# The first projections of a post-norm attention block, cut into five pieces instead of three

## The chip, the cores and the metric

The kernel runs on the 8 cores of one Trainium2 chip. Each core has a matrix engine (TensorE, PE in the profile, with its weight loads as PEld), three engines for elementwise work (VectorE or DVE, ScalarE or ACT, GpSimd or POOL) and SyncE (SP), which issues transfers. The engines run their own instruction streams in order and meet through semaphores. The time is the device time of the slowest core, in microseconds (us), as the median of three runs.

## The reference

The input x has 4 sequences of 1024 tokens with 128 features. The block is attention without a mask with 16 heads of 8 features, a residual and a normalisation, then a mixture of 8 experts of which each token takes 2, a second residual and a second normalisation:

```python
qkv = einsum('bse,ef->bsf', x, w_qkv)          # split into q, k, v, 16 heads of 8
scores = einsum('bhsd,bhtd->bhst', q, k) * scale
out = einsum('bhst,bhtd->bhsd', softmax(scores), v)
x = layernorm(x + out @ w_out)
probs = softmax(x @ router_w.T); weights, indices = top_k(probs, 2)
h = silu(x @ w13_gate[e]) * (x @ w13_up[e]); y[e] = h @ w2[e]
x = layernorm(x + sum over the 2 chosen e of weight * y[e])
```

## The kernel before, in words

Two cores share a sequence. Each core computes 512 tokens of its own (OWN), in two groups of 256 (G), against all 1024 keys (S); a PSUM bank holds 512 columns (BANK). x lies transposed in `xT_sb`, the core's own tokens first, and arrives in two halves of 512 columns. No product runs across cores.

**Rows of Q and K.** Scores are computed in a rounded float format at the speed of one pass, so each number of Q and K is held as a rounded high part and a low part (the remainder), and a head takes 32 rows of `QX` and `KX`: three row terms for each of 8 features (high by high, low by high, high by low) and rows for the shift by the row maximum. `QX` and `KX` have four depths of four heads each.

- The heads at depth 0 are made first and directly: `w_rows_sb` holds their weight columns three times, so that a projection (`project`, L441) puts out all three copies. `lift_first` (L731) lets ScalarE compute minus the rounded part for the rows that need it, and `lay_first` (L853) lets VectorE add that to the projection and write the rows. The list `FIRST` (L283) says what is projected into which bank: Q's 512 own columns into `psO`, K's first 512 into `psM`, K's last 512 into half of `wide[1]`. All three are projected at once (L448). Semaphore `first_laid` counts the lays.
- The other depths come later, in five late projections (`project_late`, L527): Q, K's first half, K's second half, and V in two halves, through `psO` and `psM`. ScalarE copies each twice (`read_late`), GpSimd forms the low part, and transfers on the queues of SP and ACT spread the row terms into `QX` and `KX` (`lay_rows`, L300).

**Order of the work.** The attention runs over 64 entries: 2 groups by 8 pairs of heads by 4 steps. For each entry there is a product for maxima (`score_max`, L464: 128 queries by 512 keys by 2 heads, into one of three double banks `wide`), reduced by VectorE (`find_max`), and, 8 entries later (AHEAD), a product for scores (`score`), whose exponential ScalarE takes and which TensorE multiplies with V (`times_v`). The loop on each engine is written out by step n from -8; step n does the scores of entry n and the maxima of entry n + 8. Late projections stand behind the products for maxima 1, 2, 3, 5 and 6 (LATE_AT). The product for maxima 2 is the first that uses K's second half; product 8 is the first that uses a later depth, and it waits for the transfers of both row sets (`k_rows_in`, `q_rows_in`). Two groups of filler products (`idle_products`) stand behind products 8 and 9.

**Waits around the change.** Product 0 waits for `first_laid` at 2, product 2 for 3. On VectorE the lay of K's second half stands behind the first maximum. `psM` serves many users in turn; `take_misc` (L523) makes each wait for the last reader of the former, and the list starts with the lay out of `psM`:

```python
misc_reader = [(first_laid, 2)]
```

The late projection of K's first half is the first that calls it. Behind the attention come the output projection, the routing and 16 steps of the experts; none of that is touched.

Of the kernel before, what the change touches and what calls it, by code (L numbers as in the profile page):

```python
# [18 lines left out]
F32 = mybir.dt.float32  # L19
BF16 = mybir.dt.bfloat16  # L20
F32R = mybir.dt.float32r
U32 = mybir.dt.uint32
ALU = mybir.AluOpType
ACT = mybir.ActivationFunctionType
# [3 lines left out]
P = 128  # L28
B, S, E = 4, 1024, 128
H, D = 16, 8  # L30
OWN = B * S // CORES
BANK = 512
GROUPS = 2
G = OWN // GROUPS
# [26 lines left out]
AHEAD = 8  # L61
# [24 lines left out]
def slot_of(pair):  # L86

    return (0, 2, 2, 0)[pair % 4], pair // 2
# [46 lines left out]
def buffer_of(kind, n):  # L135

    return (FILL_OF[kind, n] + BUFFERS - 1) % BUFFERS
# [13 lines left out]
def pair_turned_at(n):  # L151
    return [pg for pg in range(PGS) if turn_step(pg) == n]
# [8 lines left out]
def post_ln_block(nc, head_rows, xT, xres, w_qkv, w_out, router_t, w13, w2, out):  # L161
    share_scratch = nc.dram_tensor("share_scratch", (GROUPS, NX * GT, P), F32).ap()

    with ExitStack() as ctx:
        def sb(name, shape, dt=F32):
            return ctx.enter_context(nc.sbuf_tensor(name, shape, dt))

        def bank(name, columns=BANK):
            return ctx.enter_context(nc.psum_tensor(name, [P, columns], F32))

        def sem(name):
            return ctx.enter_context(nc.semaphore(name))
# [6 lines left out]
        w_qk_sb = sb("w_qk_sb", [P, 2, E])  # L179
        w_rows_sb = sb("w_rows_sb", [P, 2, P])  # L180
        w_v_sb = sb("w_v_sb", [P, E])
        lift = sb("lift", [P, 3, BANK], F32R)
        late_x = sb("late_x", [P, LATE_PARTS, BANK])
        wout_sb = sb("wout_sb", [P, E])
        router_sb = sb("router_sb", [P, NX])
# [9 lines left out]
        QX = sb("QX", [P, DEPTH, OWN], F32R)  # L195
        KX = sb("KX", [P, DEPTH, S], F32R)
# [34 lines left out]
        xT_sb = early.enter_context(nc.sbuf_tensor("xT_sb", [P, S], F32))  # L231
# [8 lines left out]
        wide = [bank(f"wide{i}", 2 * BANK) for i in range(BUFFERS)]  # L240
        psO = bank("psO")
        psM = bank("psM")
# [6 lines left out]
        x_in = [sem(f"x_in{i}") for i in range(2)]  # L249
# [6 lines left out]
        projected, lifted, first_laid = sem("projected"), sem("lifted"), sem("first_laid")  # L256
# [23 lines left out]
        out_ready, out_stored = sem("out_ready"), sem("out_stored")  # L280


        FIRST = [(QX[:, 0, :], psO[:, :], 0, 0), (KX[:, 0, 0:BANK], psM[:, :], 1, 0), (KX[:, 0, BANK:S], wide[1][:, 0:BANK], 1, 1)]  # L283

        def late_bank(j):
            return (psO, psM, psO, psO, psM)[j]
# [6 lines left out]
        def signs(kind):  # L293

            first = 0 if kind == "q" else 2
            return signs_sb[:, first:first + 1], signs_sb[:, first + 1:first + 2]
# [143 lines left out]
        def _(pe):  # L440
            def project(i):  # L441

                _, target, which, half = FIRST[i]
                pe.wait_ge(x_in[half], 16)
                nc.tensor.matmul(target, w_rows_sb[:, which, :], xT_sb[:, half * BANK:(half + 1) * BANK],  # L445
                                 start=True, stop=True).then_inc(projected, 1)

            for i in range(len(FIRST)):  # L448
                pe.wait_ge(rows_spread, FIRST[i][2] + 1)
                project(i)  # L450

# [5 lines left out]
            def buffer_free(kind, n):  # L457

                former = fill_before(kind, n)
                if former is not None:  # L460
                    pe.wait_ge(exp_done if former[0] == "scores" else max_done, former[1] + 1)

            def score_max(m):

                pg, v = divmod(m, UNITS)
                g, pair = divmod(pg, PAIRS)
                half, tile = divmod(v, GT)
                slot, at = slot_of(pair)
                for i, (first, last) in enumerate(ROW_GROUPS):
                    if (g, v) == (0, 0) and pair % 2 == 0 and at == first:  # L470
                        pe.wait_ge(k_rows_in[i], TERMS * 16)
                        pe.wait_ge(q_rows_in[i], TERMS * 16)
                if pg == 0 and tile == 0:
                    pe.wait_ge(first_laid, 2 + half)
                buffer_free("maxima", m)
                target = wide[buffer_of("maxima", m)]
                for head in range(2):
                    rows = slice((slot + head) * SLOT, (slot + head + 1) * SLOT)
                    token = g * G + tile * P
                    last = nc.tensor.matmul(target[:, head * BANK:(head + 1) * BANK], QX[rows, at, token:token + P],  # L480
                                            KX[rows, at, half * BANK:(half + 1) * BANK], start=True, stop=True)
                last.then_inc(keys_scored, 1)
# [35 lines left out]
                last.then_inc(pv_done, 1)  # L518


            misc_reader = [(first_laid, 2)]

            def take_misc(reader, count):  # L523
                if misc_reader:
# [134 lines left out]
            for n in range(-AHEAD, ENTRIES + LAG):  # L659
                if 0 <= n < ENTRIES:  # L660
                    score(n)
                if n + AHEAD < ENTRIES:
                    score_max(n + AHEAD)
                if n + AHEAD in LATE_AT:
                    project_late(LATE_AT.index(n + AHEAD))
                if n == IDLE_FROM:
                    pe.wait_ge(zero_ready, 1)
                    pe.wait_ge(late_read, len(LATE))
                if IDLE_FROM <= n < LAG:
                    idle_products(IDLE_STEP, psO[:, 0:G])  # L670
                if n >= LAG:
                    times_v(n - LAG)
                for pg in pair_turned_at(n):
                    if pg == 0:
                        pe.wait_ge(ident_ready, 1)
                    turn_max(pg)
                if PER_QUAD < n < ENTRIES - PER_QUAD and n % PER_QUAD == TURN_OUT or n == LAST_TURN:
                    turn_out(n // PER_QUAD - 1)
                if n == AT_TURN:
                    turn_att(0)  # L680
                if n == AT_PROJECT:
                    project_out(0)
                if n == AT_X1:
                    turn_x1(0)
                if n == AT_ROUTE:
                    route(0)
                if n == AT_SHARES:
                    turn_shares(0)
                if n == ENTRIES - 1:
                    gate(0)  # L690
                if n == ENTRIES:
                    up(0)
# [25 lines left out]
        def _(act):  # L718
# [6 lines left out]
            for which in range(2):  # L725
                rows = w_rows_sb[:, which, :].rearrange("p (s r) -> p s r", r=STRIDE)
# [3 lines left out]
            def lift_first(i):  # L730

                if i == 0:
                    act.wait_ge(signs_in, 16)
                act.wait_ge(projected, i + 1)
                scale, bias = signs("q" if i == 0 else "k")
                nc.scalar.activation(lift[:, i, :], FIRST[i][1], ACT.Identity, scale=scale, bias=bias).then_inc(lifted, 1)

            def read_late(j):

# [54 lines left out]

            for i in range(len(FIRST)):
                lift_first(i)
# [52 lines left out]
        def _(dve):  # L849
# [2 lines left out]

            def lay_first(i):  # L853

                rows, source, _, _ = FIRST[i]
                dve.wait_ge(lifted, i + 1)
                nc.vector.tensor_tensor(rows, source, lift[:, i, :].bitcast(F32), ALU.add).then_inc(first_laid, 1)  # L857

            nc.vector.memset(QX[:, 1:DEPTH, :].rearrange("p a t -> p (a t)").bitcast(F32), 0.0).then_inc(q_cleared, 1)
            for i in range(2):  # L860
                lay_first(i)

            def find_max(m):
# [129 lines left out]
            for n in range(-AHEAD, ENTRIES):  # L993
                m = n + AHEAD
                if m < ENTRIES:
                    find_max(m)
                    if m == 0:
                        lay_first(2)
                    if m % UNITS == UNITS - 1:
                        join_max(m // UNITS)  # L1000
                if PER_QUAD < n < ENTRIES - PER_QUAD and n % PER_QUAD == TURN_OUT:
                    normalize(n // PER_QUAD - 1)
                if n == AT_PROJECT:
                    residual(0)
                for t in range(GT):
                    if n == AT_PROJECT + 1 + t:
                        residual_statistics(0, t)
                if n == AT_PROJECT + 1 + GT:
                    moments(0)
                if n == AT_PROJECT + 2 + GT:  # L1010
                    add_eps(0)
                if n == AT_X1 - 1:
                    inverse_root(0)
                    norm1(0)
                if n == AT_X1:
                    keep_x1T()
                if n == AT_ROUTE:
                    rank_logits(0)
                    mark_taken(0)
                    share(0)  # L1020
                if n == LAST_TURN:
                    normalize(n // PER_QUAD - 1)
                if n == AT_SHARES:
                    keep_shares()
# [107 lines left out]
```

## Time and profile before

| what | value |
|---|---|
| median of three runs | 157.11 us (156.71 to 157.39) |
| the profiled execution | 156.82 us |
| its span on the slowest core (core 4) | 155.0 us |
| spans of the eight cores | 154.3 to 155.0 us |
| TensorE busy (core 4) | 141.9 us, 92% |
| VectorE busy | 119.9 us, 77% |
| ScalarE busy | 99.5 us, 64% |
| GpSimd busy | 25.7 us, 17% |
| first product for maxima on core 4 | at 10.17 us |

Busy shares are means over the whole span. The first tenth of it looks different from the rest: until 4.79 us TensorE does nothing, because weights and x are still on their way, and until about 21 us the engines hand each other single pieces of work. Times in a timeline count from the start of the span of that core. A row merges neighbouring instructions of one kind: `x2` after a row means two records. An fp32 product appears as two records. The name in square brackets is what ended the engine's idle time.

### The profile page before, as it was taken

Reading aid. Unit: us, or ns where it says so; the run is one execution under the profiler, and the core shown is the slowest. Engines: PE = TensorE matmul, PEld = TensorE weight load, DVE = VectorE, ACT = ScalarE, POOL = GpSimd, SP = SyncE. Lnnn points to the kernel's source line nnn. Section 1 sums busy time; section 2 is a strip of 40 time slices with the busy share of each in tenths; the row PEclk is TensorE's granted clock in tenths of the full one; section 3 lists DMA queues with packets and bytes.
Section 4 is the critical chain, followed back from the end, with each engine's and each line's share of the span. In section 5 each row is a group of like instructions: output and inputs, shape, how many; then the busy total and the mean of one; then the engine's idle time right before and its main releaser. Section 6 shows DMA issues by size and latency. Waiting matters only on the chain.

```text
span 155.0 us, 4277 instructions; the slowest of 8 cores (154.3 to 155.0 us)
## 1 busy us (share of the span) xinstructions
PE 141.9 (92%) x1776; PEld 98.2 (63%) x1776; DVE 119.9 (77%) x215; ACT 99.5 (64%) x149; POOL 25.7 (17%) x36
## 2 busy tenths in 40 slices
PE   0788979999999999999999999999999999999960
PEld 0332646555665655665655666576899999999850
DVE  4059989998989989989999999762079895466763
ACT  3345458898898898888888788878732672323100
POOL 8913600330330232030000001010001100001010
PEclk9999999999999999999999999999999999999996
DMA  4581357364164400000000000000640002700000
GB/s 101 117 171 34 87 133 154 97 165 104 32 160 106 102 7 0 5 1 5 0 5 1 4 3 5 0 5 2 82 193 0 6 0 30 243 4 0 0 34 34
DMA packets 6290, 8.64 MB, mean 56 GB/s; under 512 B 992, under 2 KB 3776, under 8 KB 6272
## 3 DMA queue, kind: packets, MB, share of 16 engines
q1 hardware_dynamic: 5888, 7.99, 20.9%
q10 hardware_dynamic: 384, 0.40, 1.1%
q8 instruction: 14, 0.23, 0.6%
q14 instruction: 4, 0.03, 0.1%
HBM read 6.30 MB, written 0.28 MB: 42 GB/s over the span
## 4 chain that ended last, share of the span: by engine, by line
PE 71%; issue 11%; ACT 8%; DMA 4%; DVE 3%; POOL 1%; POOLq 0%; DVEq 0%; ACTq 0%
PE psO L515 19%; PE wide L499 12%; PE wide L480 10%; ACT probs L759 5%; PE psO L655 5%; PE wide L614 5%; PE wide L616 4%; PE wide L615 4%; DMA w_qk_sb<-w_qkv 2%; PE psM L556 2%; DMA KX<-k_parts 2%; PE psM L550 1%; PE psO L445 1%; PE psM L445 1%; PE psO L455 1%
## 5 line engine op out<-in xcount | busy, mean ns | idle before, releaser
L867 DVE TENSOR_REDUCE maxima<-wide 128x2 f32<-128x1024 f32 x64 | 77.4, 1221 | 5.6 <-PE wide L480 4.4
L759 ACT ACTIVATE probs<-wide 128x1024 f32<-128x1024 f32 x64 | 65.3, 1022 | 11.3 <-PE wide L499 9.4
L515 PE MATMUL psO<-probs,VX 128*32 128x128 f32 x1024 | 41.2, 279 | 0.1
L480 PE MATMUL wide<-KX,QX 32*128 32x512 f32 x128 | 31.7, 493 | 2.8 <-DVE KX L857 1.1
L515 PEld LDWEIGHTS psO<-probs,VX 128*32 128x32 f32 x1024 | 24.1, 109 | 13.7 <-issue 11.1
L499 PE MATMUL wide<-QX,KX 32*128 32x256 f32 x256 | 32.1, 328 | 0.0
L499 PEld LDWEIGHTS wide<-QX,KX 32*128 32x128 f32 x256 | 18.9, 183 | 10.9 <-issue 8.9
L827 ACT ACTIVATE silu_sb<-wide 128x512 f32<-128x512 f32 x16 | 9.6, 598 | 17.2 <-PE wide L616 17.1
L614 PE MATMUL wide<-x1T_hi,w_hi 128*128 128x256 f32 x64 | 20.6, 322 | 0.0
L616 PE MATMUL wide<-x1T_hi,w_lo 128*128 128x256 f32 x64 | 18.1, 283 | 0.0
L615 PE MATMUL wide<-x1T_lo,w_hi 128*128 128x256 f32 x64 | 18.1, 283 | 0.0
L480 PEld LDWEIGHTS wide<-KX,QX 32*128 32x128 f32 x128 | 11.8, 181 | 10.0 <-ACT probs L759 3.0
L416 POOL TENSOR_TENSOR w_lo<-w_in,w_hi 128x512 fp32r<-128x512 f32 x8 | 10.2, 1274 | 39.8 <-ACT w_hi L753 39.8
L1030 DVE TENSOR_TENSOR silu_sb<-wide,silu_sb 128x512 f32<-128x512 f32 x16 | 10.9, 689 | 7.5 <-PE wide L616 7.5
L655 PE MATMUL psO<-hT,w_sb 128*128 128x256 f32 x60 | 14.9, 378 | 0.0
L422 POOL TENSOR_TENSOR var<-moment,minus_half 128x2 f32<-128x2 f32 x4 | 2.8, 695 | 67.0 <-DVE moment L915 67.0
L614 PEld LDWEIGHTS wide<-x1T_hi,w_hi 128*128 128x128 f32 x64 | 12.2, 190 | 0.9 <-issue 0.6
L615 PEld LDWEIGHTS wide<-x1T_lo,w_hi 128*128 128x128 f32 x64 | 12.2, 191 | 0.2
L616 PEld LDWEIGHTS wide<-x1T_hi,w_lo 128*128 128x128 f32 x64 | 12.2, 190 | 0.0
L655 PEld LDWEIGHTS psO<-hT,w_sb 128*128 128x128 f32 x60 | 10.4, 190 | 1.0
L1039 DVE TENSOR_TENSOR hT<-silu_sb,share_in 128x512 f32<-128x512 f32 x16 | 11.1, 705 | 0.0
L445 PE MATMUL psO<-xT_sb,w_rows_sb 128*128 128x512 f32 x2 | 2.1, 1142 | 4.8 <-ACT w_rows_sb L727 4.8
(118 smaller groups left out, 108.3 us busy)
## 6 DMA issues: line engine op xcount, KB each, us to landing
w_in<-w SPq DMA_DIRECT2D x8, 256.0 KB, 3.3
share_in<-share_scratch SPq DMA_DIRECT2D x2, 768.0 KB, 7.3
w_sb<-w SPq DMA_DIRECT2D x8, 128.0 KB, 4.4
KX<-k_parts SPq DMA_DIRECT2D x3, 256.0 KB, 4.5
xT_sb<-xT SPq DMA_DIRECT2D x2, 256.0 KB, 3.4
share_in<-share_scratch SPq DMA_DIRECT2D x2, 256.0 KB, 4.8
QX<-q_parts SPq DMA_DIRECT2D x3, 128.0 KB, 2.4
KX<-k_parts ACTq DMA_DIRECT2D x2, 128.0 KB, 2.6
```

The lines of the kernel that those rows point to most:

```text
L416: nc.gpsimd.tensor_tensor(w13_lo[:, e, :], w13_in[:, e % WBUF, :], w13_hi[:, e, :].bitcast(F32), ALU.subtract).then_inc(w_split, 1)
L480: last = nc.tensor.matmul(target[:, head * BANK:(head + 1) * BANK], QX[rows, at, token:token + P], KX[rows, at, half * BANK:(half + 1) * B ...
L499: last = nc.tensor.matmul(target[:, head * BANK + k * G:head * BANK + (k + 1) * G], KX[rows, at, keys], QX[rows, at, g * G:(g + 1) * G], s ...
L515: last = nc.tensor.matmul(psO[at:at + VCOLS, pg % 2 * P:(pg % 2 + 1) * P], VX[:, j * KT + k, 2 * pair + head, :], probs[:, n % PBUF, head ...
L614: nc.tensor.matmul(target, high, high_t, start=True, stop=False)
L615: nc.tensor.matmul(target, high, low_t, start=False, stop=False)
L616: return nc.tensor.matmul(target, low, high_t, start=False, stop=True)
L655: last = nc.tensor.matmul(y_bank, w2_sb[:, e, blk, :], hT[:, f % HBUF, blk, :], start=False, stop=(f in (NX - 1, STEPS - 2) and blk == BLO ...
L759: nc.scalar.activation(probs[:, n % PBUF].rearrange("p h t -> p (h t)"), wide[buffer_of("scores", n)][:, :], ACT.Exp, scale=SCALE).then_in ...
L867: nc.vector.tensor_reduce(maxima[:, pg % 2, half, :, tile], wide[buffer_of("maxima", m)][:, :].rearrange("p (h k) -> p h k", h=2), AX_X, A ...
L1030: nc.vector.tensor_tensor(silu, psB[f % BUFFERS][:, BANK:2 * BANK].rearrange("p (b t) -> p b t", b=BLOCKS), silu, ALU.mult).then_inc(up_us ...
L1039: nc.vector.tensor_tensor(hT[:, f % HBUF], silu_sb[:, f % SILUS], share_in[:, g, e, :].unsqueeze(1).to_broadcast([P, BLOCKS, G]), ALU.mult ...
```

## The change

`FIRST` now has five entries instead of three, each with its first and last column. Q's rows are first projected for the 256 tokens of the first group only (into half of `psO`). K's first half is projected in two quarters, into half of `psM` and into half of the second bank of `wide[0]`. K's second half is as before. The fifth entry is Q's second group, into half of `psM`.

TensorE projects the first four at once, and the fifth behind the first product for maxima (step n = -8). ScalarE lifts all five in order ahead of its loop. VectorE does three lays ahead of its loop, the fourth (K's second half) behind the first maximum and the fifth (Q's second group) behind the second.

The waits follow: product 0 waits for three lays, product 2 for four, and the first user of `psM` after them, the late projection of K's first half, waits for all five. `lift` grows from three to five blocks.

```diff
--- before.py
+++ after.py
@@ -179,7 +179,7 @@
         w_qk_sb = sb("w_qk_sb", [P, 2, E])
         w_rows_sb = sb("w_rows_sb", [P, 2, P])
         w_v_sb = sb("w_v_sb", [P, E])
-        lift = sb("lift", [P, 3, BANK], F32R)
+        lift = sb("lift", [P, 5, BANK], F32R)
         late_x = sb("late_x", [P, LATE_PARTS, BANK])
         wout_sb = sb("wout_sb", [P, E])
         router_sb = sb("router_sb", [P, NX])
@@ -280,7 +280,8 @@
         out_ready, out_stored = sem("out_ready"), sem("out_stored")
 
 
-        FIRST = [(QX[:, 0, :], psO[:, :], 0, 0), (KX[:, 0, 0:BANK], psM[:, :], 1, 0), (KX[:, 0, BANK:S], wide[1][:, 0:BANK], 1, 1)]
+        FIRST = [(QX[:, 0, 0:G], psO[:, 0:G], 0, 0, G), (KX[:, 0, 0:G], psM[:, 0:G], 1, 0, G), (KX[:, 0, G:BANK], wide[0][:, BANK:BANK + G], 1, G, BANK),
+                 (KX[:, 0, BANK:S], wide[1][:, 0:BANK], 1, BANK, S), (QX[:, 0, G:OWN], psM[:, 0:G], 0, G, OWN)]
 
         def late_bank(j):
             return (psO, psM, psO, psO, psM)[j]
@@ -440,12 +441,11 @@
         def _(pe):
             def project(i):
 
-                _, target, which, half = FIRST[i]
-                pe.wait_ge(x_in[half], 16)
-                nc.tensor.matmul(target, w_rows_sb[:, which, :], xT_sb[:, half * BANK:(half + 1) * BANK],
-                                 start=True, stop=True).then_inc(projected, 1)
-
-            for i in range(len(FIRST)):
+                _, target, which, first, last = FIRST[i]
+                pe.wait_ge(x_in[first // BANK], 16)
+                nc.tensor.matmul(target, w_rows_sb[:, which, :], xT_sb[:, first:last], start=True, stop=True).then_inc(projected, 1)
+
+            for i in range(len(FIRST) - 1):
                 pe.wait_ge(rows_spread, FIRST[i][2] + 1)
                 project(i)
 
@@ -471,7 +471,7 @@
                         pe.wait_ge(k_rows_in[i], TERMS * 16)
                         pe.wait_ge(q_rows_in[i], TERMS * 16)
                 if pg == 0 and tile == 0:
-                    pe.wait_ge(first_laid, 2 + half)
+                    pe.wait_ge(first_laid, 3 + half)
                 buffer_free("maxima", m)
                 target = wide[buffer_of("maxima", m)]
                 for head in range(2):
@@ -518,7 +518,7 @@
                 last.then_inc(pv_done, 1)
 
 
-            misc_reader = [(first_laid, 2)]
+            misc_reader = [(first_laid, 5)]
 
             def take_misc(reader, count):
                 if misc_reader:
@@ -661,6 +661,8 @@
                     score(n)
                 if n + AHEAD < ENTRIES:
                     score_max(n + AHEAD)
+                if n == -AHEAD:
+                    project(len(FIRST) - 1)
                 if n + AHEAD in LATE_AT:
                     project_late(LATE_AT.index(n + AHEAD))
                 if n == IDLE_FROM:
@@ -732,8 +734,9 @@
                 if i == 0:
                     act.wait_ge(signs_in, 16)
                 act.wait_ge(projected, i + 1)
-                scale, bias = signs("q" if i == 0 else "k")
-                nc.scalar.activation(lift[:, i, :], FIRST[i][1], ACT.Identity, scale=scale, bias=bias).then_inc(lifted, 1)
+                _, source, which, first, last = FIRST[i]
+                scale, bias = signs("qk"[which])
+                nc.scalar.activation(lift[:, i, 0:last - first], source, ACT.Identity, scale=scale, bias=bias).then_inc(lifted, 1)
 
             def read_late(j):
 
@@ -852,12 +855,12 @@
 
             def lay_first(i):
 
-                rows, source, _, _ = FIRST[i]
+                rows, source, _, first, last = FIRST[i]
                 dve.wait_ge(lifted, i + 1)
-                nc.vector.tensor_tensor(rows, source, lift[:, i, :].bitcast(F32), ALU.add).then_inc(first_laid, 1)
+                nc.vector.tensor_tensor(rows, source, lift[:, i, 0:last - first].bitcast(F32), ALU.add).then_inc(first_laid, 1)
 
             nc.vector.memset(QX[:, 1:DEPTH, :].rearrange("p a t -> p (a t)").bitcast(F32), 0.0).then_inc(q_cleared, 1)
-            for i in range(2):
+            for i in range(3):
                 lay_first(i)
 
             def find_max(m):
@@ -994,8 +997,8 @@
                 m = n + AHEAD
                 if m < ENTRIES:
                     find_max(m)
-                    if m == 0:
-                        lay_first(2)
+                    if m < 2:
+                        lay_first(3 + m)
                     if m % UNITS == UNITS - 1:
                         join_max(m // UNITS)
                 if PER_QUAD < n < ENTRIES - PER_QUAD and n % PER_QUAD == TURN_OUT:
```

## Rows read from the trace of the kernel before

**Rows 1.** Every core: span and mean granted TensorE clock.

```profile
core 4: 155.0 us, clock 0.991
core 5: 154.6 us, clock 0.991
core 6: 154.9 us, clock 0.995
```

**Rows 2.** Chain of waits, core 4: start us, us, what.

```profile
8.62 0.79 ACT lift L736
...
18.20 2.67 DMA KX<-k_parts
...
20.91 0.49 PE wide L480
```

**Rows 3.** Timeline, core 4: start us, us, engine, line, operation [idle before, releaser].

```profile
4.41 0.34 SPq L327 DMA_DIRECT2D xT_sb<-xT  x1
...
4.79 2.08 PE L445 MATMUL psO<-xT_sb,w_rows_sb 128*128 128x512 f32 x2 [4.79 <-ACT w_rows_sb L727]
...
7.78 0.29 PEld L445 LDWEIGHTS wide<-xT_sb,w_rows_sb 128*128 128x128 f32 x1 [0.78 <-issue]
...
8.37 1.29 PE L445 MATMUL wide<-xT_sb,w_rows_sb 128*128 128x512 f32 x2
...
10.17 0.73 PE L480 MATMUL wide<-KX,QX 32*128 32x512 f32 x4 [0.51 <-DVE KX L857]
10.71 1.23 DVE L867 TENSOR_REDUCE maxima<-wide 128x2 f32<-128x1024 f32 x1 [0.60 <-PE wide L480]
...
11.85 0.68 DVE L857 TENSOR_TENSOR KX<-wide,lift 128x512 fp32r<-128x512 f32 x1
...
12.45 3.47 DVE L867 TENSOR_REDUCE maxima<-wide 128x2 f32<-128x1024 f32 x3
...
12.59 0.50 PE L480 MATMUL wide<-KX,QX 32*128 32x512 f32 x2 [0.63 <-DVE KX L857]
...
13.02 1.12 PE L543 MATMUL psM<-xT_sb,w_qk_sb 128*128 128x512 f32 x2
```

**Rows 4.** Timeline, core 5.

```profile
4.49 2.07 PE L445 MATMUL psO<-xT_sb,w_rows_sb 128*128 128x512 f32 x2 [4.49 <-ACT w_rows_sb L727]
...
7.21 0.34 PEld L445 LDWEIGHTS wide<-xT_sb,w_rows_sb 128*128 128x128 f32 x1 [0.52 <-issue]
...
8.06 1.19 PE L445 MATMUL wide<-xT_sb,w_rows_sb 128*128 128x512 f32 x2
...
9.86 0.73 PE L480 MATMUL wide<-KX,QX 32*128 32x512 f32 x4 [0.61 <-DVE KX L857]
...
20.48 0.49 PE L480 MATMUL wide<-KX,QX 32*128 32x512 f32 x2 [0.78 <-DMA KX<-k_parts]
```

**Rows 5.** Timeline, core 6.

```profile
7.78 0.29 PEld L445 LDWEIGHTS wide<-xT_sb,w_rows_sb 128*128 128x128 f32 x1 [0.75 <-issue]
...
8.39 1.89 PE L445 MATMUL wide<-xT_sb,w_rows_sb 128*128 128x512 f32 x2
...
10.21 0.73 PE L480 MATMUL wide<-KX,QX 32*128 32x512 f32 x4
...
20.95 0.50 PE L480 MATMUL wide<-KX,QX 32*128 32x512 f32 x2 [0.90 <-DMA KX<-k_parts]
```

**Rows 6.** Readers of xT_sb, core 4: duration ns min/median/max, first and last start us.

```profile
L541 PE MATMUL psO<-w_v_sb,xT_sb x8: 275/275/377, 16.9 to 17.8; 128*128 128x128 f32 x8
...
L445 PE MATMUL psM<-xT_sb,w_rows_sb x2: 1061/1061/1061, 6.7 to 7.5; 128*128 128x512 f32 x2
...
L445 PE MATMUL wide<-xT_sb,w_rows_sb x2: 593/728/864, 8.4 to 9.1; 128*128 128x512 f32 x2
```

**Rows 7.** Page, part 6: DMA issues, count, KB each, us to landing.

```profile
xT_sb<-xT SPq DMA_DIRECT2D x2, 256.0 KB, 3.4
```

**Rows 8.** Groups by form, core 4: busy us, mean ns, idle before.

```profile
L930 DVE TENSOR_TENSOR res_sb<-psM,xres_sb 128x256 f32<-128x256 f32 x2 | 0.8, 424 | 0.6 <-PE psM L572 0.6
```

## The prediction

> **What bounds the kernel now.** I read the cores first, since the slowest sets the time, then the chain of waits, then the timeline of the first 21 us, where every edited instruction lies. The profiled execution took 156.82 us, 1.8 more than its longest span [rows 1]; it lies 0.29 under the median of the runs, 157.11.
>
> The chain shows the reader that the start is one string: lift, row, first product, and at its end the last row terms of K, a transfer of 2.67 us that lands at 20.87 and releases the ninth product for maxima (m8) at 20.91 [rows 2]. What follows is the same everywhere: span less the start of m8 is 134.1 on core 4, 154.6 - 20.48 = 134.1 on core 5 and 154.9 - 20.95 = 134.0 on core 6 [rows 1, 2, 4, 5]. So the question is only how the change moves m8 on each core.
>
> Backwards from m8: it needs K's row terms, which come from the late projections of K's two halves, k0 and k1. From k0's start to m8 it is 20.91 - 13.02 = 7.89 us on core 4 [rows 2, 3], of matmuls in a row, two ScalarE copies, one GpSimd subtraction and the transfer, none of which is edited. k0 follows m2, m2 waits for the lay of K's second half (11.85 to 12.53), and that stands on VectorE behind the first maximum, which starts at 10.71 [rows 3].
>
> **The change, part by part.** I call the new projections p0 (Q's 256 columns), p1 and p2 (K's quarters), p3 (K's second half, 512) and p4 (Q's other 256).
>
> *TensorE, before the first product m0.* A 512-column projection is two records; from psO's to wide's start it is 8.37 - 4.79 = 3.58 = 0.16 + 2 x 1.71 [rows 3], so 1.71 each, half of it per record, with 0.16 before the first column and 0.21 behind the last (a record lasts 1.061 [rows 6]). In wide a record of the same shape took 0.593 [rows 6]: the first projections run at the lower clock level, 1.2 GHz, and the rise falls inside wide's first record. That one, 0.864, lies between the two: less 0.21 it is 0.65, of which 0.45 at the lower level (0.85 a record) and 0.20 at the upper (0.43), so the clock rises at 8.37 + 0.45 = 8.8 on core 4. By its length of 1.19 the rise is near 8.4 on core 5 [rows 4]; on core 6 the whole 1.89 is at the lower level [rows 5], so the rise is after 10.
>
> p0 to p2 are 768 columns, 1.5 x 1.71 = 2.56. A 256-column record was not run in this kernel at the lower level. Lowest it streams for 0.43; highest the load of the weights (0.34 [rows 4]) comes on top, 0.77, times six records 2.0 us more. Eight records of 128 columns start within 0.9 us [rows 6], 0.13 each, though they too load weights each time; I take 0.43 and keep the upper end for a rival.
>
> p3 needs x's second half. It is issued at 4.41 [rows 3] and takes 3.4 [rows 7], so 7.8; wide's weights are loaded at 7.78 on cores 4 and 6, at 7.21 on core 5 [rows 3 to 5]. That costs nothing now, because the array is busy until 8.37. With 256 columns gone it would be free at 4.79 + 0.16 + 2.56 = 7.51, so on core 4 it waits until 7.78, streams from 7.94, does half at the lower level by 8.8 and the rest in 0.43: 9.23. On core 5: from 4.49 + 2.72 = 7.21 to 8.4 at the lower level (0.70 of it), rest 0.26: 8.66. On core 6: 7.94 + 1.71 = 9.65.
>
> *Lifts and lays ahead of m0.* Lift on 512 columns takes 0.79 [rows 2]. For 256, from half (0.39) to all of it; I take 0.56. A VectorE addition of 128x256 from PSUM took 0.424 [rows 8], a lay of 512 0.68 [rows 3]; I take 0.42, bounds 0.34 and 0.68. Third lay's end on core 4: 7.51 + 0.21 + 0.03 + 0.56 + 0.03 + 0.42 = 8.76, hidden behind p3's 9.23; with a lift of 0.79 it is 8.99, still hidden. On core 5 it is 8.46, before 8.66.
>
> So p3, which stands ahead of m0 in TensorE's queue, sets m0. m0 starts at 9.23 for 10.17 (0.94 earlier) on core 4, 8.66 for 9.86 (1.20) on core 5, 9.65 for 10.21 (0.56) on core 6 [rows 3 to 5]. The first maximum follows 0.54 later as now.
>
> *Between the first maximum and k0: the new wait.* p4 goes to psM, so k0, which uses psM, now waits for the fifth lay instead of the second, and VectorE does that lay only behind the second maximum. From the first maximum's start M: the lay of K's second half at M + 1.14, second maximum at M + 1.74 (10.71, 11.85, 12.45 [rows 3]), the Q lay again 1.14 later at M + 2.88, done at M + 3.30, k0 0.06 later at M + 3.36. Today k0 starts at M + 2.31 (13.02). So k0 comes 1.05 us later after M; with the bounds of the lay 0.97 to 1.31. Queued behind k0 on TensorE are m3, k1, m4 and all that K's rows wait for; on VectorE the third maximum is 0.42 later, but it has its product (m2, at M + 1.9) and is not last. p4 itself, 0.43 at the upper level, its lift on ScalarE and the late Q projection fill the time while m2 waits for VectorE anyway; without that cover they would cost about 1 us. SP's and POOL's queues get no new entry, and what stands in them before m8 waits for the late projections as now.
>
> *Sum* of delay less gain: core 4 1.05 - 0.94 = +0.11, core 5 1.05 - 1.20 = -0.15, core 6 1.05 - 0.56 = +0.49. Spans become 155.1, 154.45 and 155.4 [rows 1]. The slowest core moves from 155.0 to 155.4: +0.4 in an execution whose late clock falls on a core with a late second half, less where it doesn't. I take +0.35 on the median: 157.45.
>
> The first rise of the clock is thus the largest unknown: now m0 waits for the lay of K's first half, which is projected before the rise; afterwards it waits for p3, which runs across it. The Trainium skill ("TensorE: Matmul & The Clock Gate", Part 1) says that the throttled level is the default, that activity releases it, and that the moment varies from run to run with the phase at which the kernel starts. The three cores' rises agree with that; by this rule another run puts the late rise on another core, and the slowest of eight meets it more often than one core does.
>
> **The rivals.**
>
> *A, the pause isn't decisive:* K's terms have slack, and the gain arrives whole. For it: VectorE has work all through 10.71 to 15.9 [rows 3]. Against: m8's releaser is the transfer on all three cores, on 5 and 6 after TensorE had stood idle for 0.78 and 0.90 [rows 2, 4, 5]. Then the slowest core is core 6 at 154.9 - 0.56 = 154.3: 156.4; with an early rise everywhere 155.9.
>
> *B, slower: m0 doesn't move* because p3 holds it. Price: the delay of 1.05 stays whole, 158.15. It decides from a gain under 0.26 on the slowest core, that is m0 at 9.95 or later on core 6: x's second half at 8.1 under the lower level, or 0.05 us of unhidden weights on each of the six short records. For it: core 6 is already 0.56 away. Against: 7.78 is the latest load of the three cores, and the 128-column records hide theirs.
>
> *C, slower: the new pause on TensorE* (m2 done, k0 not yet allowed, 3.36 - 2.31 = 1.05 us) lowers the clock. Each K projection would take 1.71 for 0.85, both 1.7 more: 159.2. Against: pauses of 0.51 and 0.63 stand there now and the mean granted clock is 0.991 to 0.995 [rows 1, 3]. The skill's section "A second HAM failure mode: psum-queue depth-cycling" on the same page tells of short idle spells between groups of matmuls after which the clock fell again and again; by it the time would be this 159.2, and the present pauses don't bear it out.
>
> **How the numbers follow.** Forecast 0.73 (its own range 156.9 to 157.9), A 0.10, B 0.12, C 0.05. Range 156.6 to 158.2, which takes in half of A and B and leaves C out. About 0.5%, 0.79 us, is what a measurement of this kernel can tell from no change. Faster by more: the better part of A and a little of the forecast, 0.07. Slower by more: B, C and little of the forecast's end, 0.16. Within: 0.77.
>
> **What would show it.** Right: the first maximum at 9.2 to 10.3, 0.5 to 1.2 earlier by core; a short lay after the second maximum; k0 released by it, 3.3 to 3.4 after M; m8 still released by K's transfer, 0 to 0.5 later than now on most cores; 134.1 behind it. Wrong: k0 without a wait on VectorE or m8 released by something else (A), m0 at 9.95 or later on the slow core (B), projections of K of twice the length (C), or another distance from m8 to the end.

## The result, and the profile after

Over the executions in which no core or die ended late, 5 of the 20 with the change and 17 of the 20 before, the change made the kernel slower by half a per cent: the ratio to the kernel before is 1.0048, 95% interval 1.0028 to 1.0067, which is 0.75 us (0.44 to 1.05) on 157. Over all twenty the median is 160.79 us (157.04 to 164.85) against 157.04 (156.71 to 162.51), so most executions of the changed kernel lose far more than that. The profiled execution, one of the five, took 157.52 us with a longest span of 155.7.

The cores of the changed kernel, span and mean granted clock, to be held against [rows 1]:

```profile
core 3: 154.2 us, clock 1.000
core 4: 155.7 us, clock 0.993
core 5: 154.2 us, clock 1.000
...
core 7: 154.0 us, clock 0.990
```

The spread is new: 154.0 to 155.7, where it was 154.3 to 155.0. Three of these four are faster than any core before, and the fourth, which sets the time, is slower.

The chain of waits on that core 4 (start us, us, what) answers to [rows 2]:

```profile
4.51 3.47 DMA xT_sb<-xT
...
8.12 2.04 PE wide L446 x2
10.16 0.45 PE wide L480 x2
...
10.64 1.22 DVE maxima L870
11.86 0.60 DVE KX L860
12.46 1.13 DVE maxima L870
13.59 0.34 DVE QX L860
...
13.98 1.13 PE psM L543 x2
...
19.16 2.45 DMA KX<-k_parts
...
21.65 0.50 PE wide L480 x2
```

The reader is to see two things. Ahead of the first product (10.16) the chain no longer runs through a lift and a lay, but through x's second half (4.51, 3.47 us) and the half projection p3 in `wide` (8.12, 2.04 us). Behind the first maximum it runs through three more pieces of VectorE (lay, second maximum, lay) before k0 may start at 13.98. Then it is as before: 2.45 us of transfer, m8 at 21.65, and 155.7 - 21.65 = 134.05 to the end.

The same core's timeline, and below it core 5's, whose clock rises early; they answer to [rows 3] and [rows 4]:

```profile
6.22 0.56 ACT L739 ACTIVATE lift<-psO,signs_sb 128x256 fp32r<-128x256 f32 x1 [1.20 <-PE psO L446]
...
6.77 1.06 PE L446 MATMUL wide<-xT_sb,w_rows_sb 128*128 128x256 f32 x2
...
8.09 0.50 PEld L446 LDWEIGHTS wide<-xT_sb,w_rows_sb 128*128 128x128 f32 x2 [0.98 <-issue]
8.12 2.04 PE L446 MATMUL wide<-xT_sb,w_rows_sb 128*128 128x512 f32 x2 [0.29 <-DMA xT_sb<-xT]
...
13.51 0.41 DVE L860 TENSOR_TENSOR QX<-psM,lift 128x256 fp32r<-128x256 f32 x1
...
13.98 1.13 PE L543 MATMUL psM<-xT_sb,w_qk_sb 128*128 128x512 f32 x2 [0.84 <-DVE QX L860]
```

```profile
6.45 1.96 PE L446 MATMUL wide<-xT_sb,w_rows_sb 128*128 128x256 f32 x4
...
8.15 0.42 DVE L860 TENSOR_TENSOR KX<-wide,lift 128x256 fp32r<-128x256 f32 x1 [0.43 <-ACT lift L739]
...
8.63 0.50 PE L480 MATMUL wide<-KX,QX 32*128 32x512 f32 x2 [0.22 <-DVE KX L860]
...
12.50 1.13 PE L543 MATMUL psM<-xT_sb,w_qk_sb 128*128 128x512 f32 x2 [0.84 <-DVE QX L860]
```

A lift of 256 columns takes 0.56. p3 waits 0.29 for x and is at the lower clock level all through (2.04; the same two records took 1.29 in [rows 3]). The short lay (0.41) ends at 13.92, and 0.06 later k0 ends a wait of 0.84. On core 5, p2 and p3 (one row of four records) are through at 8.41, and the lay of the third piece (8.15 to 8.57) is just ahead of m0 at 8.63, so there the pieces do what they are cut for.

### The profile page after: what moved, and what is told of

The parts are those of the page before. It is cut to its first block, busy times and chain, and to the rows that moved or that the text cites. A ratio compares the mean times of both kernels' runs of the same rounds, so it can differ in the third digit from the quotient of the medians.

```text
span 155.7 us, 4290 instructions; the slowest of 8 cores (154.0 to 155.7 us)
## 1 busy us (share of the span) xinstructions
PE 142.7 (92%) x1780; PEld 99.1 (64%) x1780; DVE 120.2 (77%) x217; ACT 100.2 (64%) x151; POOL 25.7 (17%) x36
## 4 chain that ended last, share of the span: by engine, by line
PE 69%; issue 11%; ACT 7%; DMA 6%; DVE 4%; POOL 1%; POOLq 0%; DVEq 0%
PE psO L515 19%; PE wide L499 12%; PE wide L480 9%; ACT probs L762 5%; PE psO L655 5%; PE wide L614 5%; PE wide L616 4%; PE wide L615 4%; DMA w_qk_sb<-w_qkv 2%; DMA xT_sb<-xT 2%; PE psM L556 2%; DMA KX<-k_parts 2%; DVE maxima L870 2%; PE psM L550 1%; PE wide L446 1%
## 5 line engine op out<-in xcount | busy, mean ns | idle before, releaser
L417 POOL TENSOR_TENSOR w_lo<-w_in,w_hi 128x512 fp32r<-128x512 f32 x8 | 10.2, 1273 | 39.6 <-ACT w_hi L756 39.6
L899 DVE RECIPROCAL inv_sum<-psM 128x8 f32<-128x8 f32 x8 | 1.6, 199 | 6.0 <-PE psM L556 6.0
```

Source lines behind the costliest of these rows:

```text
L417: nc.gpsimd.tensor_tensor(w13_lo[:, e, :], w13_in[:, e % WBUF, :], w13_hi[:, e, :].bitcast(F32), ALU.subtract).then_inc(w_split, 1)
```

## The experiments

The theory after this reading, W: the time is lost in k0's wait for the fifth lay, and p3's exposure to x and the clock eats the gain that should pay for it on the slowest core. Rivals: X, the added pieces cost wherever they stand; C, it is the clock alone; A of the prediction, the wait is free. Two groups came later from what the first one showed.

**The early lay.** VectorE does the fifth lay right behind the fourth.

```diff
-                    if m < 2:
-                        lay_first(3 + m)
+                    if m == 0:
+                        lay_first(3)
+                        lay_first(4)
```

> The changed kernel, with the lay of Q's second group moved ahead of the second maximum, so that VectorE does it right behind the lay of K's second half. Theory W (the time is lost in k0's wait for the fifth lay, which stands behind the second maximum): from the first maximum's start to k0 it is 2.3 us again, for 3.34 in the changed kernel, the ninth product for maxima comes 1.0 us earlier, and the time is about 1.0 us under the changed kernel's, 0.998 of the kernel before. Theory X (the added pieces cost, five lifts and lays and more weight loads, wherever they stand): 1.005 as with the change. Theory C (only the late rise of the clock under the half projection p3 costs): 1.005 too, with the ninth product moved by no more than 0.2.

Six executions took 159.41 to 164.84; no ratio was formed, so of the time it decides nothing. In its trace k0 comes 2.42 to 2.43 us after the first maximum on cores 2, 3 and 5, near the 2.3 of W, and these end at 153.5 to 154.2. Cores 1, 6 and 7 end at 159.6 to 163.0; core 6's end and one of its products for maxima:

```profile
core 6: 163.0 us, clock 1.000
```

```profile
27.76 0.79 PE L480 MATMUL wide<-KX,QX 32*128 32x512 f32 x2
```

Such a product takes 0.50 in [rows 3], so this core is still at the lower clock level at 27.8, although its mean clock reads 1.000. Something else had become larger than what was to be measured.

**The fifth piece moved away.** Projection, lift and lay of Q's second group stand behind the product for maxima 7, and k0 waits for two lays.

```diff
...
-                if n == -AHEAD:
-                    project(len(FIRST) - 1)
+                if n + AHEAD == 7:
+                    take_misc(first_laid, 5)
+                    project(len(FIRST) - 1)
...
```

> The changed kernel, with the projection, lift and lay of Q's second group moved as a whole behind the last late projection (behind the product for maxima 7), so that k0 waits for two lays again. W: k0 2.3 us after the first maximum's start, ninth product within 0.2 us of the variant with the early lay, time 0.998 of the kernel before. X: a further 0.3 to 0.9 us better than the variant with the early lay, because the fifth lift, lay and projection are gone from the first 15 us. C: 1.005.

Ratio 1.0386 (1.0341 to 1.0432): no theory had this. Six of its eight cores end at 153.5 to 154.3, none later than the fastest core before, with k0 2.30 to 2.32 after the first maximum, as W has it; core 3 ends at 157.2 and core 4 at 160.4. On core 4, windows of the start (stretch, length, busy PE, PEld, DVE, ACT, POOL, granted clock, DMA), and three of its rows:

```profile
12.00:14.00 2.00, 2.00 (x5) 0.40 (x3) 1.80 (x4) 0.73 (x2) 0.00 (x0) 1.00 0.00 0
...
22.00:24.00 2.00, 2.00 (x9) 1.34 (x8) 0.79 (x1) 0.59 (x1) 0.00 (x0) 1.00 0.71 189
```

```profile
13.88 2.08 PE L543 MATMUL psM<-xT_sb,w_qk_sb 128*128 128x512 f32 x2
...
22.37 0.79 PE L480 MATMUL wide<-KX,QX 32*128 32x512 f32 x2
...
24.75 0.50 PE L480 MATMUL wide<-KX,QX 32*128 32x512 f32 x2
```

TensorE is busy in all of these stretches and of those between, and a late projection takes 2.08 where [rows 3] has 1.12, a product for maxima 0.79 for 0.50: the lower level, until 24.75. (The clock column has no record ahead of the first rise and prints 1.00; the lengths of the records decide there, as they did in [rows 6].) So the rise, which came by 10.2 on every core of the changed kernel's trace, can come some 15 us later, and this core ends 6 to 7 us behind the six.

**The wait by itself.** The kernel before, with k0 waiting for the end of the second maximum.

```diff
+                if j == 1:
+                    pe.wait_ge(max_done, 2)
```

> The kernel before, with one wait added: k0 waits for the end of the second maximum. Nothing else is changed. W: k0 starts at about 13.7 on a core where it started at 13.0, the ninth product comes 0.7 us later and so does the end: 1.0045 of the kernel before. Rival A of the prediction (K's row terms have slack, so that the wait costs nothing): 1.000, with the ninth product released by something else.

Ratio 1.0287 (1.0259 to 1.0315). Five of the cores in its trace do what W says: k0 3.01 us after the first maximum for 2.31 and ends of 154.9 to 155.5. The other three end at 157.0, 158.7 and 158.0. Core 5, k0's row and the windows:

```profile
13.39 1.13 PE L545 MATMUL psM<-xT_sb,w_qk_sb 128*128 128x512 f32 x2 [0.63 <-DVE maxima L869]
```

```profile
12.00:14.00 2.00, 1.11 (x4) 0.48 (x4) 2.00 (x3) 0.73 (x2) 1.11 (x1) 1.00 0.12 33
...
15.00:16.00 1.00, 1.00 (x4) 0.45 (x2) 0.94 (x1) 0.62 (x2) 0.23 (x1) 0.50 0.24 66
...
22.00:24.00 2.00, 2.00 (x14) 1.72 (x14) 0.78 (x1) 0.45 (x1) 0.00 (x0) 0.50 0.66 152
24.00:26.00 2.00, 1.74 (x15) 0.66 (x7) 1.69 (x3) 1.16 (x2) 0.00 (x0) 0.76 0.00 0
26.00:28.00 2.00, 2.00 (x19) 1.28 (x18) 1.96 (x2) 1.49 (x3) 0.00 (x0) 1.00 0.00 1
```

Here the granted clock is in the rows: 1.00 until 14, 0.50 (1.2 GHz) from 15 on, back between 24 and 26. Ahead of the fall TensorE had stood idle 0.63 us for k0's new wait, and was busy 1.11 of the two microseconds from 12 to 14. That is rival C, in the place where the prediction had it, behind a pause of 0.63 only. The five other cores have the same pause (0.63 or 0.64) and no fall.

**Fillers ahead of the projections.** 15 products on a zeroed tile, from about 1 us on, so that TensorE works before weights and x are there. First on the changed kernel.

```diff
...
+WARM = 15
...
+            pe.wait_ge(zero_ready, 1)
+            for _ in range(WARM):
+                nc.tensor.matmul(wide[2][:, 0:G], zero_sb[:, 0:P], zero_sb[:, 0:G], start=True, stop=True)
```

> The changed kernel with 15 filler products of 256 columns on a zeroed tile on TensorE from about 1 us on, ahead of the first projection, so that the clock has risen before or early in the projections. W with p3 exposed to the clock: p0 to p3 run at the upper level, the half projection then starts with the landing of x's second half and takes 0.85 us, the first maximum starts between 8.6 and 9.9 on all cores, the latest core gains most (0.8 us), and the time is 0.998 to 1.000 of the kernel before. If the clock has no part in it (W alone, or X): 1.005. C: 0.994, because all of the loss and the gain hang on the clock.

1.001 (0.9982 to 1.0039), 0.001 above what W with p3 exposed had named and clear of the 1.005 of W alone and X and of the 0.994 of C: no core of the trace ends over 154.9, the first maximum starts at 8.59 to 9.72, and k0 still 3.34 later.

> The kernel before with 15 filler products on TensorE ahead of the first projection. Theory K (TensorE's clock, by what TensorE does in the first 15 us, decides more than the pieces and the wait do): the clock rises by 7 on every core, the first three projections run at the upper level, and m0 starts when the projection of K's second half is through, which then hangs on the landing of x's second half: 8.9 to 9.3, 0.7 to 1.0 earlier; all follows in the old distances (k0 2.3 us after the first maximum's start), 0.9935 of the kernel before. Theory W alone (the clock's level doesn't matter before m0, the lays do): 1.000.

The kernel before with the same fillers: 0.9942 (0.9923 to 0.9961), the fastest version of this study. Core 4:

```profile
1.06 3.38 PE L451 MATMUL wide<-zero_sb 128*128 128x256 bf16 x15 [1.06 <-DVE zero_sb L855]
...
6.19 1.02 PE L446 MATMUL psM<-xT_sb,w_rows_sb 128*128 128x512 f32 x2
...
8.15 1.10 PE L446 MATMUL wide<-xT_sb,w_rows_sb 128*128 128x512 f32 x2 [0.94 <-DMA xT_sb<-xT]
...
9.18 0.73 PE L485 MATMUL wide<-KX,QX 32*128 32x512 f32 x4
```

The second projection takes 1.02 for its two records, where [rows 6] has 1.061 for each, and m0 now follows the third one, which waits 0.94 for x: on this core, with the clock up, x's second half is what limits. The cut of Q and K gives the same m0 there: with the change and fillers it starts at 9.18 on core 4 too.

> The changed kernel with the lay of Q's second group moved ahead of the second maximum and with the 15 filler products. K and W together: the clock rises by 7, no core ends over 156.5, m0 at 9.0 to 9.2 as in the changed kernel with fillers, k0 2.3 us after the first maximum instead of 3.34, so 1.0 us under the changed kernel with fillers: 0.994 of the kernel before, within 0.002 of the kernel before with fillers. X (added pieces cost): 0.997 or more. If the early lay itself lets the clock stay low: over 1.01, as without fillers.

0.9964 (0.9938 to 0.9989). k0 is 2.43 after the first maximum, 0.91 less than with the fillers alone, and the ratio 0.0046 lower, 0.7 us; the intervals of the two leave it loose. The kernel before with fillers is 0.0022 lower, with overlapping intervals. The interval here takes in the 0.994 of K and W and the 0.997 of X, so X is not excluded. Against the expectation, two of the twelve executions have a core that ends late, at 158.3 and 163.9.

> The kernel before with the wait of k0 for the second maximum and with the 15 filler products. K: if the clock stays up, the wait costs its 0.7 us and no more, so 0.998; if the pause ahead of k0 lets it fall again on some cores (the fillers are all issued before the first projection), those cores end at 158 to 160 and the ratio is 1.015 to 1.03. Rival A (no cost of the wait): 0.9935, as the kernel before with fillers.

1.0206 (1.0175 to 1.0237). k0 3.01 after the first maximum; seven cores of the trace end at 153.4 to 154.9, core 1 at 155.7 with a mean clock of 0.979. So the fillers ahead of the projections didn't keep the clock from falling behind the later pause.

**Fillers in the pauses.** The changed kernel has two new pauses of TensorE: between p2 and p3, and between m2 and k0. Fillers in both, and in each alone:

```diff
+                if i == 3:
+                    pe.wait_ge(zero_ready, 1)
+                    for _ in range(4):
+                        nc.tensor.matmul(wide[2][:, 0:G], zero_sb[:, 0:P], zero_sb[:, 0:G], start=True, stop=True)
                 project(i)
...
+                if n + AHEAD == 2:
+                    idle_products(7, wide[2][:, 0:G])
                 if n + AHEAD in LATE_AT:
```

> The changed kernel with filler products in its two pauses: 4 between p2 and p3 (where TensorE waits for x's second half) and 7 between m2 and k0 (where it waits for the fifth lay). K: the clock rises between 7 and 10.2 on every core and doesn't fall, no core ends over 156.5; the fillers ahead of p3 may hold it by up to 0.5; 1.002 to 1.006 of the kernel before. If the columns taken from the first projections are what delays the rise, and not the pauses: cores at 157 and more remain, ratio over 1.01.

Both: 1.0052 (1.0034 to 1.0071). All eight executions lie between 157.43 and 158.26.

> The changed kernel with 4 filler products between p2 and p3 alone (the pause for x's second half), none ahead of k0. If the pause ahead of p3 is what lets the clock rise late: all cores rise by 10.3, as with fillers in both pauses, and 1.005 of the kernel before with no core over 157. If it is the pause ahead of k0: cores whose clock rises after 11 or falls near 13 to 16 remain, ends at 157 to 163, ratio over 1.01.

Ahead of p3 alone: 1.0046 (1.0027 to 1.0065), all cores of the trace between 154.6 and 155.9. Its slowest core, 5:

```profile
7.28 1.06 PE L453 MATMUL wide<-zero_sb 128*128 128x256 bf16 x4
...
8.13 1.92 PE L446 MATMUL wide<-xT_sb,w_rows_sb 128*128 128x512 f32 x2
...
9.98 0.78 PE L484 MATMUL wide<-KX,QX 32*128 32x512 f32 x2
...
11.32 0.50 PE L484 MATMUL wide<-KX,QX 32*128 32x512 f32 x2
```

p3 takes 1.92 at the lower level, the first product 0.78, the next 0.50: the rise, between 10 and 11, is late but not missed.

> The changed kernel with 7 filler products between m2 and k0 alone, none ahead of p3. The other half of the comparison: if the pause ahead of p3 decides, late rises remain on some cores (ends at 157 and more, as in the changed kernel); if the pause ahead of k0 decides, all cores rise by 10.3 and stay, 1.005. If each pause matters, both variants show late cores.

Ahead of k0 alone: 1.0263 (1.0219 to 1.0306). Ends of two cores and the timeline of core 3:

```profile
core 0: 154.3 us, clock 0.992
...
core 3: 158.8 us, clock 0.996
```

```profile
6.56 3.20 PE L446 MATMUL wide<-xT_sb,w_rows_sb 128*128 128x256 f32 x4
...
9.69 0.79 PE L480 MATMUL wide<-KX,QX 32*128 32x512 f32 x2
...
12.29 2.08 PE L543 MATMUL psO<-xT_sb,w_qk_sb 128*128 128x512 f32 x2
...
16.48 1.65 PE L543 MATMUL psM<-xT_sb,w_qk_sb 128*128 128x512 f32 x2
...
18.07 0.50 PE L480 MATMUL wide<-KX,QX 32*128 32x512 f32 x2
```

Projections of 2.08, products of 0.79, until inside the projection at 16.48 (1.65): the rise comes there, and the end is 4.5 us behind core 0's. So the fillers ahead of p3 keep the rise from being missed, and those ahead of k0 don't. Whether what they make up for is the pause ahead of p3 (0.29 to 0.67 us on three cores of the changed kernel's trace) or that the change leaves less to project ahead of it, these runs don't separate.

**Wait and pieces, with the rise secured.** The early lay with the four fillers ahead of p3.

> The changed kernel with the lay of Q's second group moved ahead of the second maximum and 4 filler products between p2 and p3. With the clock rising by 10.3 on all cores this shows the wait by itself: k0 2.43 us after the first maximum for 3.34 with the change, so 0.9 us less than with fillers in both pauses (1.0052): 0.999 to 1.000 of the kernel before, which means that the pieces bring the slowest core next to nothing. If the early lay leaves the clock low (as it did without fillers), over 1.01.

0.9995 (0.9978 to 1.0012), as expected. On its slowest core:

```profile
10.63 1.23 DVE L874 TENSOR_REDUCE maxima<-wide 128x2 f32<-128x1024 f32 x1 [2.27 <-PE wide L484]
...
11.59 1.13 PE L547 MATMUL psO<-xT_sb,w_qk_sb 128*128 128x512 f32 x2
...
12.37 0.41 DVE L864 TENSOR_TENSOR QX<-psM,lift 128x256 fp32r<-128x256 f32 x1
...
13.07 1.12 PE L547 MATMUL psM<-xT_sb,w_qk_sb 128*128 128x512 f32 x2
...
20.95 0.50 PE L484 MATMUL wide<-KX,QX 32*128 32x512 f32 x2 [0.69 <-DMA KX<-k_parts]
```

The lay follows the other one, k0 is 2.44 after the first maximum, m8 at 20.95, end 154.9. Against the fillers ahead of p3 alone it is 0.0051 less, 0.8 us: what it costs that the fifth lay stands behind the second maximum, by itself.

**Late projections one product earlier,** on the kernel before with fillers.

```diff
-LATE_AT = [1, 2, 3, 5, 6]
+LATE_AT = [0, 1, 2, 5, 6]
```

> The kernel before with the 15 filler products ahead of the first projection, and the late projections of Q and of K's halves one product earlier (behind the products for maxima 0, 1 and 2 instead of 1, 2 and 3). If K's row terms set the start of the ninth product, k0 starts about 1.3 us after the first maximum instead of 2.3, the ninth product comes 0.5 to 0.9 earlier, and the time is 0.989 to 0.991 of the kernel before. If VectorE's chain of maxima sets it by then: 0.993 to 0.994, as with the fillers alone.

1.0096 (1.0061 to 1.0132), the wrong way. k0 is early (1.37 after the first maximum), but on core 5:

```profile
15.28 0.37 PE L555 MATMUL psM<-ident,row_max 128*4 128x128 f32 x1 [1.61 <-DVE row_max L880]
```

```profile
14.00:16.00 2.00, 0.72 (x3) 0.37 (x3) 1.97 (x3) 0.60 (x2) 1.56 (x2) 0.78 0.09 27
16.00:18.00 2.00, 2.00 (x10) 1.70 (x8) 1.48 (x2) 0.00 (x0) 0.00 (x0) 0.50 0.50 103
```

TensorE then stands idle 1.61 us for the row maximum, and the clock falls. Seven of the eight cores have such a fall in the trace; core 4 has the same pause (1.60) and none.

## Why the prediction was right, and where it was off

*How far it was right.* The forecast of 157.45 and its range, 156.6 to 158.2, are met by the executions in which no core ends late. Over all twenty the median, 160.79, lies outside that range, and no term of the sum stands for the difference. In the other fifteen, one to four cores end at 157.4 to 163.0 us, 35 of all 160 core ends. What follows is on the executions that the sum describes, and *The chance of C* on the others.

*What bounds the start* held. From m8 to the end it is 133.9 to 134.05 on all eight cores; the prediction had 134.1. k0 sets m8, and A fell.

*The added wait* held: k0 3.33 to 3.35 after the first maximum on all eight cores, worked out as 3.36. Its price by itself is 0.8 us between the two filled variants, for 1.05 in the prediction. The early lay wins back 0.91 of the distance. The other 0.12 is TensorE's queue, which the prediction took as covered: with p4 in front, the late Q projection starts 0.96 after the first maximum (11.59 on the slowest core with the early lay and fillers) and m2 and k0 follow it, k0 without a wait on VectorE. And from k0 to m8 it is 0.14 longer with the early lay, on the mean of the eight cores.

*The pieces* held: lift 0.56, lay 0.42, 0.43 for a short record, so weights are hidden also at the lower level. On core 5 m0 came at 8.63 for a computed 8.66, but that is partly luck: p3 was through at 8.41, and the third lay, done at 8.57, set m0, where the prediction had p3 last. So it is on cores 3, 5 and 7; on the other five p3 set m0.

*The gain on the slowest core* was mis-sized, and that is the difference between +0.35 and +0.75 us. The prediction gave a core with late x and late clock 0.56. On core 4 of the profile x's second half landed at 7.98 and p3's weights were loaded at 8.09, 0.3 later than in [rows 5]; p3 ran at the lower level to its end, and m0 came at 10.10, 0.11 before that of [rows 5] and 0.07 before that of [rows 3]. That is rival B's place (m0 at 9.95 or later), reached by its first way. The end moved by 0.7, and not by the 0.9 or so that this leaves of the wait, because from k0 to m8 it was 7.67 for 7.89: K's transfer took 2.45 for the 2.67 of [rows 2]. The three rows for x from one execution were taken as its spread; the slowest of eight cores meets later ones.

*The chance of C* was too low, and its place incomplete. It was priced by the pause ahead of k0 alone. The kernel with only that pause (the wait added to the kernel before) shows the fall of the clock, with mean clocks of 0.966 to 0.980 on the three cores that have it, so the mechanism exists. In the changed kernel no core of the twenty executions has a mean clock under 0.989. The larger risk there is the start of the projections, where the rise can be missed, and that leaves no mark in the mean clock (1.000 on the early lay's core 6). Three traces show a missed rise, of the early lay, of the variant with the fifth piece moved and of that with fillers ahead of k0 alone, all built from the changed kernel.

No trace of the changed kernel itself with a missed rise was taken, so that its longest executions have this cause is inferred, not shown. The counts of cores that end at 157 or later with a mean clock of 0.99 or more speak for it: 35 of 160 with the change, 15, 9 and 13 of 48 in the three variants just named, none of 256 in the three variants with four fillers ahead of p3, and 1 of 456 in the runs of the kernel before beside the experiments.

The argument that kept C at 0.05, pauses of 0.51 and 0.63 in the kernel before that don't lower the clock, was no bound: a further pause of the same 0.63 brought a fall on three cores of eight. The Trainium skill ("TensorE: Matmul & The Clock Gate", section "A second HAM failure mode: psum-queue depth-cycling") tells of short idle spells between groups of matmuls after which the clock fell and rose again. The prediction set it aside; the traces of the wait by itself (0.63 us, three cores of eight) and of the late projections moved (1.61 us, seven of eight) agree with it as far as one fall and one rise go, and a fall that comes again and again is in neither.

## What to carry to other kernels

An edit of what TensorE does before its clock has risen is judged by all executions and all cores, and not only by what the critical path saves in a good one: here the cut cost 0.75 us in executions without a late core, and the median over all executions moved by 3.75. A buffer that a new user borrows hands its reader's place in the queue on to the next user: here a 0.4 us lay behind a 1.2 us maximum cost 0.8 us at the end. The cheapest edit of the study was work that nobody needs, ahead of the data: it brought 0.6%, and no version with the cut of Q and K was measured as low, though the interval of the best of them, the early lay with fillers, overlaps.

## What the runs showed of the hardware that was not expected

- A rise can come late on a core that is busy throughout. In the variant with the fifth piece moved, core 4 was busy in all of every stretch from 10 to 24 us and at the lower level until 24.75, while in the kernel before every core of the trace had risen by 10.2.
- A fall to 0.50 that lasted some 10 us came behind a pause of 0.63 us (core 5 of the kernel before with the wait). The same pause left the clock up on five other cores of that trace, and one of 0.83 or 0.84, ahead of k0 in the changed kernel's profile, on all eight. What tells them apart stays open.
- The clock column of a window prints 1.00 before the first recorded rise. Two records of the same shape, 1.061 and 0.593, say more.
